# Gated experts in single blocks of 128 rows, each with its own load and split of weights in three parts

## The chip, the core and the metric

The kernel runs on one core of one Trainium2 chip. The metric is the device time of one execution in microseconds (us). The engines are PE (TensorE), ACT (ScalarE), DVE (VectorE), POOL (GpSimd) and SP (SyncE); each works through its own queue in order and waits on semaphores. DMA transfers are issued from the queues of SP, ACT and POOL and are carried by 16 DMA engines.

## The reference

Two layers of graph network, attention and mixture of experts on 1250 nodes of 768 features, in float32. The change is in the last mixture of experts (`_L1_ffn_ref`): 16 gated experts, of which each node takes two.

```python
scores = jax.nn.softmax(xf @ gate_w.T, axis=-1)
topw, topi = jax.lax.top_k(scores, 2)
comb = zeros((1250, 16)).at[arange(1250)[:, None], topi].set(topw)
h = jax.nn.silu(einsum('td,eid->tei', xf, w1)) * einsum('td,eid->tei', xf, w3)   # 256 hidden
h = h * comb[:, :, None]
y = einsum('tei,edi->td', h, w2)
```

Evaluated on its inputs, the reference sends these numbers of rows to the 16 experts: 130, 279, 128, 134, 172, 108, 143, 178, 90, 100, 179, 87, 144, 234, 138, 256. They add up to 2500 = 2 x 1250.

## The kernel before

The program is a chain of stages, each a block of code for all engines with a barrier at its end. The last of them are: the router (`router_stage` "r1") gives each (node, choice) a row number in a table in HBM, `expert_rows`, so that the rows of one expert stand together; the shared expert; `scatter_stage` writes the nodes into the table by indirect DMAs; `block_stage` "e1" runs the experts over the table in place; `combine_stage` gathers two rows for each node, weights and adds them.

Rows are handed out in **groups** of 256 (`GROUP`): an expert with n rows takes n/256 groups, rounded up, and the rest of its last group is left as it stands. A group is two **blocks** of 128 rows. The experts' weights come group by group: one load of `e_w` columns 0 to 3071 (w1 and w3, 1536 KB; "w" in the semaphores) and one of columns 3072 to 4607 (w2, 768 KB; "v"), into one of two buffers. float32 products are made of three passes over rounded parts, so ACT copies each weight part to `e_wh` (`weights_high`, `rest_high`) and DVE subtracts to get `e_wl` (`weights_low`, `rest_low`). The group's number is read on SP from `group_expert`, a table of experts. The number of loop turns, each of two groups (four blocks), is known on the chip (`more_quads`).

For each block j: SP loads `e_x` (384 KB); PE transposes it (`turn_x`), ACT and DVE split it (`e_xh`, `e_xl`); PE makes 18 matmuls of 512 columns (`product`); ACT takes the sigmoid (`e_sg`), DVE multiplies twice (`e_hid`); PE transposes the hidden values (`turn_hidden`), ACT and DVE split them (`e_hh`, `e_hl`); PE makes 12 matmuls of 384 columns (`result`); ACT copies to `e_y` and issues the store of 384 KB. PE is written one block ahead: a step is turn_hidden(j-1), turn_x(j+1), product(j), result(j-1). The split of the next group's wide part stands on ACT and DVE in the first block of a group, ahead of that block's sigmoid and `e_hid`; the narrow part's stands in the second block, behind them.

The layer-0 experts ("e0", not gated) use the same `block_stage` with 8 experts. At the program's start `expert_rows` is cleared by stores of 1536 KB, 512 rows each, issued by ACT in `linear_attention_stage`.

Of the kernel before, what the change touches and what calls it, by code (L numbers as in the profile page):

```python
# [22 lines left out]
P = 128  # L23
# [13 lines left out]
NG1 = (2 * T // GROUP + 16 + 1) // 2 * 2  # L37
# [152 lines left out]
def linear_attention_stage(k, w_kv, w_q, rows_dram):  # L190
# [15 lines left out]
    with ExitStack() as ctx:  # L206
# [36 lines left out]
        with nc.Block(no_gpsimd_drain=True) as block:  # L243
# [61 lines left out]
            def _(act):  # L305
# [16 lines left out]
                for n in range(2 * TILES):  # L322
                    if n in (1, TILES + 1):
                        weights_high(n // TILES + 1)
                    act.wait_ge(s["kv_low"], n + 1)
                    nc.scalar.activation(low[:, n % 2, :], low[:, n % 2, :], ACT.Exp).then_inc(s["kv_exp"], 1)
                    if n < NG1 // 2:

                        act.dma_start(blocks[:, 4 * n:4 * n + 4, :], zeros[:].unsqueeze(1).broadcast_to([P, 4, D])).then_inc(cleared, 16)
# [8 lines left out]
                act.wait_ge(cleared, 16 * (NG1 // 2))  # L338
# [544 lines left out]
def router_stage(k, name, E, rw_dram, rb_dram, renormalise, comb_dram, NG):  # L883
# [9 lines left out]
    with ExitStack() as ctx:  # L893
# [25 lines left out]
        with nc.Block(no_gpsimd_drain=True) as block:  # L919
# [10 lines left out]
            @block.gpsimd  # L930
            def _(pool):
                nc.gpsimd.memset(before[:], 0.0).then_inc(consts, 1)
                pool.wait_ge(consts, 1)

                nc.gpsimd.affine_select(out=before[:], in_=before[:], compare_op=ALU.is_ge, fill=1.0, base=0,
                                        pattern=[[-1, NT]], channel_multiplier=1).then_inc(consts, 1)
                pool.wait_ge(consts, 2)
                nc.gpsimd.iota(thr[:], [[GROUP, TILES]], base=0, channel_multiplier=0,
                               allow_small_or_imprecise_dtypes=True).then_inc(consts, 1)
                pool.wait_ge(consts, 3)  # L940
                nc.gpsimd.iota(bidx[:], [[1, NG]], base=0, channel_multiplier=0,
                               allow_small_or_imprecise_dtypes=True).then_inc(consts, 1)
# [32 lines left out]
            def _(dve):  # L975
# [59 lines left out]
                ch.then(nc.vector.tensor_scalar(nblk[:], start[:, 0:E], float(GROUP), None, ALU.mult))  # L1035
# [129 lines left out]
def block_stage(k, name, NG, E, w_dram, rows_dram, gated):  # L1165
# [8 lines left out]
    W1 = FC * 512 if gated else WC // 2  # L1174
    KH = 2
    s = {n: k.sem(f"{name}_{n}") for n in (
        "x_turned", "x_high", "x_split", "w_high", "w_split", "v_high", "v_split", "h_done", "sig", "u1", "hidden", "h_turned",
        "h_high", "h_split", "y_done", "y_out")}
    used = s["h_done" if gated else "y_done"]
    xl, wl, vl, st = ([k.sem(f"{name}_{n}{h}") for h in range(2)] for n in ("x_in", "w_in", "v_in", "stored"))  # L1180
    with ExitStack() as ctx:
# [7 lines left out]
        if gated:  # L1189
            sg = k.sb(f"{name}_sg", [P, 256], ctx=ctx)  # L1190
            hid = k.sb(f"{name}_hid", [P, 2, 256], ctx=ctx)
            hhi = k.sb(f"{name}_hh", [P, KH, P], F32R, ctx=ctx)
            hlo = k.sb(f"{name}_hl", [P, KH, P], F32R, ctx=ctx)

# [18 lines left out]
        with nc.Block(no_gpsimd_drain=True) as block:  # L1213
# [18 lines left out]
            def _(pe):  # L1232
# [7 lines left out]
                def product(b):  # L1240

                    pe.wait_ge(s["x_split"], b.j + 1)
                    if b.opens:
                        pe.wait_ge(s["w_split"], b.g + 1)
                    if gated:
                        ge(pe, s["hidden"], b.j - 1)
                        for f in range(FC):
                            mm = three_passes(nc, ps[:, 2 + b.x, :], (xhi[:, b.x, f, :], xlo[:, b.x, f, :]),
                                              (whi[:, b.w, 512 * f:512 * f + 512], wlo[:, b.w, 512 * f:512 * f + 512]),
                                              f == 0, f == FC - 1)  # L1250
                        mm.then_inc(s["h_done"], 1)
                    else:
                        ge(pe, s["y_out"], b.j - 1)
                        for f in range(FC):
                            if D * f == W1 and b.opens:
                                pe.wait_ge(s["v_split"], b.g + 1)
                            for q in range(2):
                                c0 = D * f + HALF * q
                                mm = three_passes(nc, ps[:, 2 + 2 * b.x + q, 0:HALF], (xhi[:, b.x, f, :], xlo[:, b.x, f, :]),
                                                  (whi[:, b.w, c0:c0 + HALF], wlo[:, b.w, c0:c0 + HALF]), f == 0, f == FC - 1)  # L1260
                        mm.then_inc(s["y_done"], 1)

                def turn_hidden(b):
                    pe.wait_ge(s["hidden"], b.j + 1)
                    ge(pe, s["h_split"], b.j)
                    for f in range(KH):
                        mm = nc.tensor.transpose(ps[:, 4, P * f:P * f + P], hid[:, b.x, P * f:P * f + P], k.ident[:])
                    mm.then_inc(s["h_turned"], 1)

                def result(b):  # L1270
                    pe.wait_ge(s["h_split"], b.j + 1)
                    pe.wait_ge(s["v_split"], b.g + 1)
                    ge(pe, s["y_out"], b.j)
                    for f in range(KH):
                        for q in range(2):
                            c0 = W1 + D * f + HALF * q
                            mm = three_passes(nc, ps[:, 5 + q, 0:HALF], (hhi[:, f, :], hlo[:, f, :]),
                                              (whi[:, b.w, c0:c0 + HALF], wlo[:, b.w, c0:c0 + HALF]), f == 0, f == KH - 1)
                    mm.then_inc(s["y_done"], 1)

                def step(b):
                    if gated and not b.first:
                        turn_hidden(b.before())
# [3 lines left out]
                    if gated and not b.first:  # L1287
                        result(b.before())
                turn_x(Block(0, 0))
                b = run(pe, step)  # L1290
                if gated:
                    turn_hidden(b)
                    result(b)

            @block.scalar
            def _(act):
# [16 lines left out]
                def hidden_high(b):  # L1313
                    act.wait_ge(s["h_turned"], b.j + 1)
                    ge(act, s["y_done"], b.j)
                    nc.scalar.activation(hhi[:].rearrange("p f n -> p (f n)"), ps[:, 4, 0:256], ACT.Copy).then_inc(s["h_high"], 1)

                def y_out(b):
                    act.wait_ge(s["y_done"], b.j + 1)
                    ge(act, st[b.x], 16 * b.g)  # L1320
                    c = 5 if gated else 2 + 2 * b.x
# [5 lines left out]
                def step(b):  # L1327
                    if gated and not b.first:
                        hidden_high(b.before())
# [4 lines left out]
                    if gated:  # L1334
                        act.wait_ge(s["h_done"], b.j + 1)
                        ge(act, s["u1"], b.j)
                        nc.scalar.activation(sg[:], ps[:, 2 + b.x, 0:256], ACT.Sigmoid).then_inc(s["sig"], 1)
                    if not b.opens and not b.last_group:
                        rest_high(b.next_group())
                    if not gated:  # L1340
                        y_out(b)
                    elif not b.first:
                        y_out(b.before())
# [4 lines left out]
                if gated:  # L1348
                    hidden_high(b)
                    y_out(b)  # L1350
# [5 lines left out]
            def _(dve):  # L1356
# [16 lines left out]
                def hidden_low(b):  # L1373
                    dve.wait_ge(s["h_high"], b.j + 1)
                    nc.vector.tensor_tensor(hlo[:].rearrange("p f n -> p (f n)"), ps[:, 4, 0:256],
                                            hhi[:].rearrange("p f n -> p (f n)").bitcast(F32), ALU.subtract).then_inc(s["h_split"], 1)

                def step(b):
                    if gated and not b.first:
                        hidden_low(b.before())  # L1380
# [4 lines left out]
                    if gated:  # L1385
                        dve.wait_ge(s["sig"], b.j + 1)
                        nc.vector.tensor_tensor(hid[:, b.x, :], ps[:, 2 + b.x, 0:256], sg[:], ALU.mult).then_inc(s["u1"], 1)
                        dve.wait_ge(s["u1"], b.j + 1)
                        nc.vector.tensor_tensor(hid[:, b.x, :], ps[:, 2 + b.x, 256:512], hid[:, b.x, :], ALU.mult)\
                            .then_inc(s["hidden"], 1)  # L1390
# [5 lines left out]
                b = run(dve, step)  # L1396
                if gated:
                    hidden_low(b)


def routed_bias_stage(k, eb_dram, comb_dram, E):
# [3 lines left out]
    with ExitStack() as ctx:  # L1405
        eb = k.sb("rb_b", [E, D], ctx=ctx)
        ct = k.sb("rb_comb", [E, TP], ctx=ctx)
        with nc.Block(no_gpsimd_drain=True) as block:
# [16 lines left out]
            def _(dve):  # L1425
                for o in range(FC):
# [3 lines left out]
                    nc.vector.tensor_tensor(xo, xo, ps[:, g:g + CH, 0:CW], ALU.add).then_inc(out, 1)  # L1430


def flow_attention_stage(k, w_qk, b_qk, w_v, b_v, x_keep):
# [19 lines left out]
    with ExitStack() as ctx:  # L1453
# [16 lines left out]
        acc = k.sb("fa_acc", [P, 2 * FC], ctx=ctx)  # L1470
# [1345 lines left out]
def program(nc, a, out):  # L2816
    with ExitStack() as ctx:
# [20 lines left out]
        rows = nc.dram_tensor("expert_rows", (NG1 * GROUP, D), F32, kind="Internal").ap()  # L2838
# [20 lines left out]
        router_stage(k, "r0", 8, a["L0_router_w"], a["L0_router_b"], True, comb0, NG0)  # L2859
        scatter_stage(k, "s0", rows)  # L2860
        block_stage(k, "e0", NG0, 8, a["L0_experts"], rows, False)
# [23 lines left out]
        router_stage(k, "r1", 16, a["L1_gate_w"], None, False, None, NG1)  # L2885
        shared_expert_stage(k, a["L1_sw13"], a["L1_sw2"])
        scatter_stage(k, "s1", rows)
        block_stage(k, "e1", NG1, 16, a["L1_experts"], rows, True)
# [68 lines left out]
```

## Time and profile before

| | |
|---|---|
| median of 3 runs | 3418.83 us (3417.61 to 3419.79) |
| profiled execution | 3419.33 us |
| its span, first to last instruction | 3417.5 us |
| mean granted TensorE clock | 0.885 of 2.4 GHz |
| PE, DVE, ACT, POOL busy | 81%, 46%, 24%, 8% of the span |
| bytes moved by DMA | 314.16 MB, mean 92 GB/s |

Busy shares are over a span of some thirty stages with different limits. The stage e1 begins with its first load at 3029.79 us and the indirect DMAs of the stage behind it begin near 3363 us, so it fills about a tenth of the span. KB are of 1024 bytes, MB and GB are decimal, as in the profile.

### The profile page before, as it was taken

What the parts mean: (1) busy time and instruction counts of PE and PEld (TensorE: products, weight loads), DVE (VectorE), ACT (ScalarE), POOL (GpSimd) and SP (SyncE); (2) the same over time, 40 slices, a digit from 0 to 9 for tenths busy, and PEclk for the clock granted to TensorE, in tenths of its full rate; (3) what the DMA queues carried; (4) which work ended last, traced back from release to release, by engine and by line L of the source; (5) the groups of instructions that cost most, each with busy time, mean ns of one, the idle gap of its engine ahead of it and who ended that gap; (6) DMA issues with size and microseconds to landing.
All of it is one profiled execution on the core that took longest, in us unless ns stands there. A gap on an engine that the chain in (4) does not pass through costs nothing. (4 is left out here: it accounts for less than half of the span.)

```text
span 3417.5 us, 33039 instructions
## 1 busy us (share of the span) xinstructions
PE 2779.7 (81%) x12314; PEld 2152.4 (63%) x12314; DVE 1567.5 (46%) x2432; ACT 835.8 (24%) x1175; POOL 259.5 (8%) x251
## 2 busy tenths in 40 slices
PE   5996979896299669999999699977945967938884
PEld 4984555694299538776777455546943547627773
DVE  4358874314155443132344488852136443125554
ACT  2110121201255213201222344422102112124551
POOL 0000000000200300000000133310002100010002
PEclk9998989996599769979999899997977978969996
DMA  5400012200688402001033422014220001076655
GB/s 176 169 24 3 15 65 92 92 10 1 193 284 288 154 1 89 28 11 52 28 111 94 124 61 61 31 50 115 61 68 15 0 1 56 17 224 223 230 203 159
DMA packets 112415, 314.16 MB, mean 92 GB/s; under 512 B 42805, under 2 KB 52686, under 8 KB 102976
## 3 DMA queue, kind: packets, MB, share of 16 engines
q1 hardware_dynamic: 71556, 224.26, 20.3%
q10 hardware_dynamic: 22816, 57.44, 4.5%
q0 software_dynamic: 17920, 30.81, 3.5%
q8 instruction: 80, 1.31, 0.2%
q14 instruction: 43, 0.34, 0.0%
HBM read 215.33 MB, written 97.05 MB: 91 GB/s over the span
## 5 line engine op out<-in xcount | busy, mean ns | idle before, releaser
L2118 PE MATMUL ps<-g_p,g_h 125*128 125x418 f32 x960 | 341.2, 516 | 25.8 <-DVE g_p L2216 25.8
L2118 PEld LDWEIGHTS ps<-g_p,g_h 125*128 125x128 f32 x960 | 182.5, 190 | 182.3 <-issue 182.1
L1140 PE MATMUL ps<-e_wh,e_xh 128*128 128x384 f32 (+1 forms) x600 | 222.8, 371 | 0.4 <-DVE e_wl L1359 0.4
L1140 PE MATMUL ps<-e_wh,e_xl 128*128 128x384 f32 (+1 forms) x600 | 215.8, 360 | 0.0
L1140 PE MATMUL ps<-e_wl,e_xh 128*128 128x384 f32 (+1 forms) x600 | 215.6, 359 | 0.0
L1369 DVE TENSOR_TENSOR e_xl<-ps,e_xh 128x768 fp32r<-128x768 f32 x68 | 65.1, 958 | 216.2 <-ACT e_xh L1310 216.2
L1237 PE MATMUL ps<-ident,e_x 128*128 128x128 f32 x408 | 60.1, 287 | 114.3 <-DMA e_x<-expert_rows 114.3
L1140 PE MATMUL ps<-w_hi,h_hi 128*125 128x384 f32 x320 | 113.7, 355 | 43.0 <-DVE w_lo L2705 43.0
L2393 PE MATMUL ps<-g_p,normed 125*128 125x418 f32 x360 | 129.4, 521 | 19.5 <-DVE g_p L2572 19.5
L2209 DVE SCALAR_TENSOR_TENSOR ps<-g_rows,g_logits,normed 125x418 f32<-125x418 f32 x120 | 127.4, 1071 | 22.1 <-ACT normed L2139 10.5
L562 PE MATMUL ps<-hot_src,hot_dst 125*125 125x418 f16 x588 | 125.5, 370 | 2.9 <-DVE hot_dst L506 2.8
L687 PE MATMUL ps<-counts,x 125*128 125x418 f32 x360 | 126.7, 514 | 0.0
L1237 PEld LDWEIGHTS ps<-ident,e_x 128*128 128x128 f32 x408 | 50.4, 148 | 116.5 <-DMA e_x<-expert_rows 115.4
L1359 DVE TENSOR_TENSOR e_wl<-e_w,e_wh 128x3072 fp32r<-128x3072 f32 (+1 forms) x34 | 101.4, 2982 | 46.3 <-ACT e_wh L1300 46.3
L1140 PEld LDWEIGHTS ps<-e_wh,e_xl 128*128 128x128 f32 x600 | 114.4, 191 | 9.7
L1140 PEld LDWEIGHTS ps<-e_wh,e_xh 128*128 128x128 f32 x600 | 115.1, 192 | 8.6 <-issue 0.7
L1140 PEld LDWEIGHTS ps<-e_wl,e_xh 128*128 128x128 f32 x600 | 115.2, 192 | 8.1
L2189 POOL TENSOR_TENSOR normed<-normed,g_p 125x418 f32<-125x418 f32 x108 | 109.7, 1016 | 123.0 <-DVE g_p L2216 119.2
L2393 PEld LDWEIGHTS ps<-g_p,normed 125*128 125x128 f32 x360 | 69.1, 192 | 79.0 <-issue 59.2
L505 DVE TENSOR_SCALAR hot_src<-index_row,edge_float 125x1254 f16<-125x1254 f16 x196 | 106.7, 544 | 25.6 <-PE ps L555 23.9
L1140 PE MATMUL ps<-attT_lo,la_hi 128*125 128x384 f32 x360 | 104.0, 344 | 12.5 <-DVE attT_lo L345 12.3
L1140 PE MATMUL ps<-w_lo,h_hi 128*125 128x384 f32 x320 | 111.5, 349 | 0.0
(432 smaller groups left out, 6019.5 us busy)
## 6 DMA issues: line engine op xcount, KB each, us to landing
e_w<-in_L_experts SPq DMA_DIRECT2D x32, 1152.0 KB, 6.2
e_w<-in_L_experts SPq DMA_DIRECT2D x18, 1536.0 KB, 7.2
e_x<-expert_rows SPq DMA_DIRECT2D x68, 384.0 KB, 5.1
expert_rows<-e_y ACTq DMA_DIRECT2D x68, 384.0 KB, 3.5
expert_rows<-la_zeros ACTq DMA_DIRECT2D x13, 1536.0 KB, 15.2
e_w<-in_L_experts SPq DMA_DIRECT2D x18, 768.0 KB, 5.0
h<-normed SPq DMA_DIRECT2D x48, 209.0 KB, 1.9
h_tile<-h SPq DMA_DIRECT2D x10, 1000.0 KB, 5.6
```

Of the source, the lines that this page charges most:

```text
L505: nc.vector.tensor_scalar(hs[:, u, :], idx[:], ef[:, 0, bass.ds(e, 1)], None, ALU.is_equal)
L562: mm = nc.tensor.matmul(ps[0:NT, b + c, 0:CW], hd[:, u, :], hs[:, u, cols(c)], start=False, stop=False, skip_group_check=True)
L687: mm = nc.tensor.matmul(ps[:, 3 * (f % 2) + c, 0:CW], k.x_node[:, t, P * f:P * f + P], k.counts[:, t, cols(c)], start=(t == 0), stop=(t == ...
L1140: mm = nc.tensor.matmul(out, lhs[a], rhs[b], start=(start and m == 0), stop=(stop and m == 2))
L1237: mm = nc.tensor.transpose(ps[:, f // 3, P * (f % 3):P * (f % 3) + P], x[:, b.x, P * f:P * f + P], k.ident[:])
L1359: nc.vector.tensor_tensor(wlo[:, b.w, 0:W1], w[:, b.w, 0:W1], whi[:, b.w, 0:W1].bitcast(F32), ALU.subtract)\
L1369: nc.vector.tensor_tensor(xlo[:, b.x, :, :].rearrange("p (b f) n -> p b (f n)", b=2), ps[:, 0:2, 0:3 * P], xhi[:, b.x, :, :].rearrange("p ...
L2118: mm = nc.tensor.matmul(ps[:, f, 0:CW], h_sb[:, i % 2, t, P * f:P * f + P], pr[:, n % 2, t, :], start=(t == 0), stop=(t == TILES - 1))
L2189: nc.gpsimd.tensor_tensor(sm[:, n % 2, :], sm[:, n % 2, :], pr[:, n % 2, t, :], ALU.add)\
L2209: nc.vector.scalar_tensor_tensor(out=t1(m), in0=rows[0:NT, i, 0, cols(c)], scalar=k.al[:, t, i:i + 1], in1=t2[:, m % 2, :], op0=ALU.add, o ...
L2393: mm = nc.tensor.matmul(ps[:, f, 0:CW], h_sb[:, i % HB, t, P * f:P * f + P], pr[:, n % 2, t, :], start=(t == 0), stop=(t == TILES - 1))
```

## The change

`GROUP` stays for layer 0. For layer 1 the router hands out rows in units of 128 (its new argument `size`), so a block has its own expert. `block_stage` keeps only the plain experts and e1 runs a new `gated_block_stage`, in which every block loads and splits its own weights in three parts of 1536 columns, 768 KB each: a (first half of the wide part), b (second half), v (w2). Each part has two buffers, semaphores of its own, and its own place in each engine's step. The loop turn is two blocks. Half a product (9 matmuls) waits for a, the other half for b.

```diff
-NG1 = (2 * T // GROUP + 16 + 1) // 2 * 2
+NG1 = (2 * T // P + 16 + 1) // 2 * 2
+SLOTS = max(NG0 * GROUP, NG1 * P)
...
-                    if n < NG1 // 2:
+                    if n < SLOTS // (4 * P):
...
-                nc.gpsimd.iota(thr[:], [[GROUP, TILES]], base=0, channel_multiplier=0,
+                nc.gpsimd.iota(thr[:], [[size, TILES]], base=0, channel_multiplier=0,
...
+    PART = {"a": (slice(0, WA), al), "b": (slice(WA, W1), bl), "v": (slice(W1, WC), vl)}
...
+                def part_in(b, n):
+                    part, landed = PART[n]
+                    e = sp.value_load(k.group_expert[0:1, bass.ds(b.j, 1)], min_val=0, max_val=E - 1)
+                    ge(sp, s[n + "_split"], b.j - 1)
+                    sp.dma_start(w[:, b.x, part], w_dram[bass.ds(e, 1), :, part].rearrange("e p n -> (e p) n")).then_inc(landed[b.x], 16)
...
+                def step(b):
+                    if not b.end:
+                        part_in(b.second(), "a")
+                        x_in(b.second())
+                        part_in(b.second(), "b")
+                    if not b.last:
+                        part_in(b.next(), "v")
...
+                    for f in range(FC):
+                        if f == 0:
+                            pe.wait_ge(s["a_split"], b.j + 1)
+                        if 512 * f == WA:
+                            pe.wait_ge(s["b_split"], b.j + 1)
...
+                def high(b, n):
+                    part, landed = PART[n]
+                    act.wait_ge(landed[b.x], 16 * (b.i + 1))
+                    ge(act, s["y_done" if n == "v" else "h_done"], b.j - 1)
+                    nc.scalar.activation(whi[:, b.x, part], w[:, b.x, part], ACT.Copy).then_inc(s[n + "_high"], 1)
...
-        acc = k.sb("fa_acc", [P, 2 * FC], ctx=ctx)
+        acc = part[:].rearrange("p i c -> p (i c)")[:, 0:2 * FC]
...
-        rows = nc.dram_tensor("expert_rows", (NG1 * GROUP, D), F32, kind="Internal").ap()
+        rows = nc.dram_tensor("expert_rows", (SLOTS, D), F32, kind="Internal").ap()
...
-        router_stage(k, "r1", 16, a["L1_gate_w"], None, False, None, NG1)
+        router_stage(k, "r1", 16, a["L1_gate_w"], None, False, None, NG1, P)
...
-        block_stage(k, "e1", NG1, 16, a["L1_experts"], rows, True)
+        gated_block_stage(k, "e1", NG1, 16, a["L1_experts"], rows)
```

(`b.next()` is the block behind b, `b.second()` the one behind that, in the same buffers as b.) On SP, the loop turn held four blocks of rows (`e_x`) and two loads of two parts for two groups. It was:

```order
L1225 DMA e_x<-expert_rows 128x768
...
L1219 DMA e_w<-in_L_experts 128x3072
L1221 ISA
L1221 DMA e_w<-in_L_experts 128x1536
L1225 ISA
L1225 DMA e_x<-expert_rows 128x768
```

Now one block is this, part a, rows, part b, part v (L1438 is `part_in`, L1436 its reading of `group_expert`):

```order
L1438 DMA e_w<-in_L_experts 128x1536
L1432 ISA
L1432 DMA e_x<-expert_rows 128x768
L1436 TENSOR_LOAD group_expert
L1436 ISA x2
L1438 ISA
L1438 DMA e_w<-in_L_experts 128x1536
L1436 ISA
L1436 TENSOR_LOAD group_expert
L1436 ISA x2
L1438 ISA
L1438 DMA e_w<-in_L_experts 128x1536
```

So the loads of weights went from two in two blocks to three in each block, and the rows of a block now stand between the parts. On DVE the first block of a group was this in the loop (`e_hl` and `e_xl` are the splits of hidden values and rows):

```order
L1375 TENSOR_TENSOR e_hl<-ps,e_hh 128x256
...
L1369 TENSOR_TENSOR e_xl<-ps,e_xh 128x768
...
L1359 TENSOR_TENSOR e_wl<-e_w,e_wh 128x3072
...
L1387 TENSOR_TENSOR e_hid<-ps,e_sg 128x256
L1389 TENSOR_TENSOR e_hid<-ps,e_hid 128x256
```

Now every block is this on DVE (b of the next block, then v of this one and a of the next but one):

```order
L1576 TENSOR_TENSOR e_hl<-ps,e_hh 128x256
...
L1570 TENSOR_TENSOR e_xl<-ps,e_xh 128x768
L1565 TENSOR_TENSOR e_wl<-e_w,e_wh 128x1536
...
L1586 TENSOR_TENSOR e_hid<-ps,e_sg 128x256
L1588 TENSOR_TENSOR e_hid<-ps,e_hid 128x256
L1565 TENSOR_TENSOR e_wl<-e_w,e_wh 128x1536
```

One split of 1536 columns stands ahead of `e_hid` where one of 3072 stood, and two stand behind it. ACT's step has the same shape:

```order
L1525 ACTIVATE e_hh<-ps 128x256
L1517 REGISTER_ALU
L1519 ACTIVATE e_xh<-ps 128x768
L1514 ACTIVATE e_wh<-e_w 128x1536 x2
L1544 ACTIVATE e_sg<-ps 128x256
L1514 ACTIVATE e_wh<-e_w 128x1536
L1425 REGISTER_ALU
L1530 ACTIVATE e_y<-ps 128x768
L1533 ISA
L1533 DMA expert_rows<-e_y 128x768
```

The two copies ahead of the sigmoid are b of the next block and v of this one; each waits for its load to land.

## Rows read from the trace of the kernel before

**Rows 1.** Operations that write or read the hidden tile (count, durations, first and last start).

```profile
L1267 PE MATMUL ps<-ident,e_hid x72: 270/272/472, 3055.5 to 3354.2; 128*128 128x128 f32 x72
```

**Rows 2.** Busy time by stretch, for most of the stage: length, engines, PEclk, DMA share, GB/s.

```profile
3060.00:3330.00 270.00, 231.96 (x1192) 202.33 (x1191) 147.15 (x156) 135.75 (x157) 0.00 (x0) 0.97 0.63 221
```

**Rows 3.** Timeline of two blocks of one group: start, duration, instruction, [idle before it <- releaser].

```profile
3221.26 0.38 PE L1267 MATMUL ps<-ident,e_hid 128*128 128x128 f32 x2
...
3221.55 0.81 ACT L1322 ACTIVATE e_y<-ps 128x768 f32<-128x768 f32 x1 [0.43 <-PE ps L1140]
...
3222.06 0.47 PE L1140 MATMUL ps<-e_wh,e_xh 128*128 128x512 f32 x1
...
3223.30 0.39 ACT L1316 ACTIVATE e_hh<-ps 128x256 fp32r<-128x256 f32 x1 [0.94 <-ACT e_y L1322]
...
3224.27 2.78 ACT L1300 ACTIVATE e_wh<-e_w 128x3072 fp32r<-128x3072 f32 x1
...
3226.26 0.33 PE L1140 MATMUL ps<-e_wh,e_hh 128*128 128x384 f32 x1
...
3227.08 3.36 DVE L1359 TENSOR_TENSOR e_wl<-e_w,e_wh 128x3072 fp32r<-128x3072 f32 x1 [1.70 <-ACT e_wh L1300]
...
3228.20 0.34 PE L1140 MATMUL ps<-e_wh,e_hl 128*128 128x384 f32 x1
...
3230.35 0.42 DVE L1387 TENSOR_TENSOR e_hid<-ps,e_sg 128x256 f32<-128x256 f32 x1
...
3231.28 0.44 PE L1267 MATMUL ps<-ident,e_hid 128*128 128x128 f32 x2 [2.75 <-DVE e_hid L1389]
```

**Rows 4.** Waits from 3060 to 3330 us: total, times, longest.

```profile
PE ps L1267 <- DVE e_hid L1389: 38.0, 15, 2.8
```

**Rows 5.** ACT's groups of instructions from 3060 to 3330 us: busy, mean ns | idle before.

```profile
L1310 ACT ACTIVATE e_xh<-ps 128x768 fp32r<-128x768 f32 x31 | 25.1, 810 | 6.2 <-PE ps L1237 6.1
L1305 ACT ACTIVATE e_wh<-e_w 128x1536 fp32r<-128x1536 f32 x16 | 23.6, 1478 | 0.0
L1316 ACT ACTIVATE e_hh<-ps 128x256 fp32r<-128x256 f32 x31 | 11.9, 385 | 44.2 <-PE ps L1267 32.2 <-ACT e_y L1322 11.9
```

**Rows 6.** DVE's groups of instructions in the same stretch.

```profile
L1369 DVE TENSOR_TENSOR e_xl<-ps,e_xh 128x768 fp32r<-128x768 f32 x31 | 29.7, 958 | 16.6 <-ACT e_xh L1310 16.6
L1364 DVE TENSOR_TENSOR e_wl<-e_w,e_wh 128x1536 fp32r<-128x1536 f32 x16 | 28.1, 1758 | 7.9 <-ACT e_wh L1305 7.9
L1389 DVE TENSOR_TENSOR e_hid<-ps,e_hid 128x256 f32<-128x256 f32 x31 | 13.1, 424 | 1.1
```

**Rows 7.** Busy time by stretch: loads before the first product; clearing stores; layer-0 experts.

```profile
3032.00:3046.00 14.00, 1.91 (x8) 1.51 (x9) 2.93 (x2) 4.83 (x3) 0.00 (x0) 0.50 0.97 401
930.00:1130.00 200.00, 200.00 (x1207) 199.10 (x1205) 101.74 (x59) 104.89 (x86) 0.00 (x0) 0.99 0.81 278
60.00:100.00 40.00, 40.00 (x230) 40.00 (x229) 16.19 (x26) 11.51 (x15) 0.00 (x0) 1.00 0.97 372
```

**Rows 8.** DMA queues from 3060 to 3330 us (packets, MB, share of 16 engines), and one issue.

```profile
q1 hardware_dynamic: 8771, 47.42, 50.7%
q10 hardware_dynamic: 4464, 12.19, 12.6%
...
e_w<-in_L_experts SPq DMA_DIRECT2D x15, 768.0 KB, 4.9
```

**Rows 9.** Timeline of the stage's start.

```profile
3029.79 0.34 SPq L1219 DMA_DIRECT2D e_w<-in_L_experts  x1
...
3038.95 1.54 PE L1237 MATMUL ps<-ident,e_x 128*128 128x128 f32 x6 [53.89 <-DMA e_x<-expert_rows]
...
3047.53 0.77 PE L1140 MATMUL ps<-e_wh,e_xh 128*128 128x512 f32 x1 [0.36 <-DVE e_wl L1359]
```

**Rows 10.** The router's comparison table: durations of its two uses and their shapes.

```profile
L1033 DVE TENSOR_TENSOR r_past<-r_bidx,r_start x2: 297/438/578, 860.2 to 2825.9; 1x144 f32<-1x144 f32 x1, 1x416 f32<-1x416 f32 x1
```

**Rows 11.** Busy time in one short stretch behind an idle of PE.

```profile
3070.00:3075.00 5.00, 2.84 (x12) 2.51 (x13) 3.07 (x5) 1.98 (x3) 0.00 (x0) 0.78 0.27 87
```

More of the change, by code:

```diff
@@ L337, in _ @@
                         weights_high(KV + p + 2)
-                act.wait_ge(cleared, 16 * (NG1 // 2))
+                act.wait_ge(cleared, 16 * (SLOTS // (4 * P)))
             @block.vector
@@ L880, in _, with router_stage @@
                 roots(2)
-def router_stage(k, name, E, rw_dram, rb_dram, renormalise, comb_dram, NG):
+def router_stage(k, name, E, rw_dram, rb_dram, renormalise, comb_dram, NG, size):
     nc, ps = k.nc, k.ps
@@ L1034, in _ @@
                                                 start[0:1, 1:E + 1].unsqueeze(1).broadcast_to([1, NG, E]), ALU.is_ge))
-                ch.then(nc.vector.tensor_scalar(nblk[:], start[:, 0:E], float(GROUP), None, ALU.mult))
+                ch.then(nc.vector.tensor_scalar(nblk[:], start[:, 0:E], float(size), None, ALU.mult))
                 ch.step(nc.vector.tensor_reduce(bex[:], past[:], AX_X, ALU.add))
@@ L1162, in next_group, with block_stage @@
         return Block(self.i, 2) if self.w == 0 else Block(self.i + 1, 0)
-def block_stage(k, name, NG, E, w_dram, rows_dram, gated):
+def block_stage(k, name, NG, E, w_dram, rows_dram):
     nc, ps = k.nc, k.ps
     WC = FC * D
-    W1 = FC * 512 if gated else WC // 2
-    KH = 2
+    W1 = WC // 2
     s = {n: k.sem(f"{name}_{n}") for n in (
-        "x_turned", "x_high", "x_split", "w_high", "w_split", "v_high", "v_split", "h_done", "sig", "u1", "hidden", "h_turned",
-        "h_high", "h_split", "y_done", "y_out")}
-    used = s["h_done" if gated else "y_done"]
+        "x_turned", "x_high", "x_split", "w_high", "w_split", "v_high", "v_split", "y_done", "y_out")}
+    used = s["y_done"]
     xl, wl, vl, st = ([k.sem(f"{name}_{n}{h}") for h in range(2)] for n in ("x_in", "w_in", "v_in", "stored"))
@@ L1188, in block_stage @@
         y = k.sb(f"{name}_y", [P, 2, D], ctx=ctx)
[L1189 to L1193, printed above, removed]
         def run(eng, step):
@@ L1244, in product @@
                         pe.wait_ge(s["w_split"], b.g + 1)
[L1245 to L1274, printed above, removed]
+                    ge(pe, s["y_out"], b.j - 1)
@@ L1275, in result @@
+                    for f in range(FC):
+                        if D * f == W1 and b.opens:
+                            pe.wait_ge(s["v_split"], b.g + 1)
                         for q in range(2):
-                            c0 = W1 + D * f + HALF * q
-                            mm = three_passes(nc, ps[:, 5 + q, 0:HALF], (hhi[:, f, :], hlo[:, f, :]),
-                                              (whi[:, b.w, c0:c0 + HALF], wlo[:, b.w, c0:c0 + HALF]), f == 0, f == KH - 1)
+                            c0 = D * f + HALF * q
+                            mm = three_passes(nc, ps[:, 2 + 2 * b.x + q, 0:HALF], (xhi[:, b.x, f, :], xlo[:, b.x, f, :]),
+                                              (whi[:, b.w, c0:c0 + HALF], wlo[:, b.w, c0:c0 + HALF]), f == 0, f == FC - 1)
@@ L1279, in result @@
                     mm.then_inc(s["y_done"], 1)
                 def step(b):
-                    if gated and not b.first:
-                        turn_hidden(b.before())
                     if not b.last:
@@ L1286, in step @@
                     product(b)
-                    if gated and not b.first:
-                        result(b.before())
                 turn_x(Block(0, 0))
[L1290 to L1293, printed above, removed]
+                run(pe, step)
             @block.scalar
@@ L1311, in x_high @@
                                          ACT.Copy).then_inc(s["x_high"], 1)
[L1313 to L1316, printed above, removed]
                 def y_out(b):
@@ L1320, in y_out @@
                     ge(act, st[b.x], 16 * b.g)
-                    c = 5 if gated else 2 + 2 * b.x
+                    c = 2 + 2 * b.x
                     nc.scalar.activation(y[:, b.x, :].rearrange("p (b n) -> p b n", b=2), ps[:, c:c + 2, 0:HALF],
@@ L1327, in step @@
                 def step(b):
-                    if gated and not b.first:
-                        hidden_high(b.before())
                     if not b.last:
@@ L1333, in step @@
                         weights_high(b.next_group())
[L1334 to L1337, printed above, removed]
                     if not b.opens and not b.last_group:
                         rest_high(b.next_group())
[L1340 to L1343, printed above, removed]
+                    y_out(b)
                 x_high(Block(0, 0))
@@ L1347, in _ @@
                 b = run(act, step)
-                if gated:
-                    hidden_high(b)
-                    y_out(b)
                 for h in range(2):
@@ L1371, in x_low @@
                                             ALU.subtract).then_inc(s["x_split"], 1)
[L1373 to L1376, printed above, removed]
                 def step(b):
-                    if gated and not b.first:
-                        hidden_low(b.before())
                     if not b.last:
@@ L1384, in step @@
                         weights_low(b.next_group())
[L1385 to L1390, printed above, removed]
                     if not b.opens and not b.last_group:
@@ L1395, in _ @@
                 rest_low(Block(0, 0))
-                b = run(dve, step)
-                if gated:
-                    hidden_low(b)
+                run(dve, step)
 def routed_bias_stage(k, eb_dram, comb_dram, E):
@@ L1430, in _, with __init__, next, before @@
                     nc.vector.tensor_tensor(xo, xo, ps[:, g:g + CH, 0:CW], ALU.add).then_inc(out, 1)
+class Single:
+    def __init__(self, i, m, end=False):
+        self.i, self.m = i, m
+        self.j, self.x = 2 * i + m, m
+        self.first = isinstance(i, int) and i == 0 and m == 0
+        self.end, self.last = end, end and m == 1
+    def next(self):
+        return Single(self.i, 1) if self.m == 0 else Single(self.i + 1, 0)
+    def before(self):
+        return Single(self.i, 0) if self.m == 1 else Single(self.i - 1, 1)
+    def second(self):
+        return Single(self.i + 1, self.m)
@@ L2858, in program @@
         norm_stage(k, "ln1")
-        router_stage(k, "r0", 8, a["L0_router_w"], a["L0_router_b"], True, comb0, NG0)
+        router_stage(k, "r0", 8, a["L0_router_w"], a["L0_router_b"], True, comb0, NG0, GROUP)
         scatter_stage(k, "s0", rows)
-        block_stage(k, "e0", NG0, 8, a["L0_experts"], rows, False)
+        block_stage(k, "e0", NG0, 8, a["L0_experts"], rows)
         combine_stage(k, "c0", rows)
```

170 lines of the change are left out of this document (added).

## Prediction

> **What bounds the kernel now.** The change touches one stage, e1, so I read that stage and not the shares over the span. First its length: the tile view of the hidden values has one turn_hidden per block, two transposes each; 72 of them are 36 blocks, and the first and the last start 3055.5 and 3354.2 us [rows 1]. 35 steps in 298.7 us are 8.53 us a block. Next, who is full: in 270 us of it PE is busy 232, DVE 147, ACT 136, and the DMA engines 63% at 221 GB/s [rows 2]. Nobody is full, so a wait sets the pace, and the timeline of a pair of blocks shows which [rows 3]. The second block of a group begins its step at 3221.26 and its last matmul starts at 3228.20; with 0.17 us for that one (12 of them start between 3226.26 and 3228.20) PE's own work is 7.1 us a block. Then PE idles 2.75 us until `e_hid`, which stands on DVE behind the wide split of 3.36 us, itself late because ACT's copy of 2.78 us began only at 3224.27. The list of waits finds this 15 times, 38.0 us in all [rows 4]: once in each group. So now a pair costs two times 7.1 plus about 2.7, some 17 us, and the transfers have a third of their time free.
>
> **How many blocks.** 36 blocks are 18 groups; from the counts, groups of 256 are 17 (two each for 279, one for each other expert, 256 exactly one), made even. In units of 128 the counts give 2, 3, 1, 2, 2, 1, 2, 2, 1, 1, 2, 1, 2, 2, 2, 2 = 28, already even. Eight blocks go. Two experts stand exactly on an edge (128 and 256 rows); one row more in either would make 30 blocks. In the reference no row whose second and third expert score nearly alike has one of these two as its third, so I take 28.
>
> **The price of a new block, engine by engine.** With every block alike, I ask of each resource what it needs for one.
>
> PE: the same instructions, 7.1 us.
>
> DVE: three splits of 1536 columns at 1.758, the rows' split at 0.958, three operations of 256 columns at 0.424 (the hidden split has the same shape as the two products) [rows 6]: 5.27 + 0.96 + 1.27 = 7.5 us. The split of the weights, 5.1 us in two blocks before, is now paid in each.
>
> ACT: three copies at 1.478, 0.81 for the rows, 0.385 twice (hidden values; the sigmoid has the same shape) [rows 5]: 6.0 us. The store adds more than its copy of 0.81: from the copy's start at 3221.55 to the next start at 3223.30, with the hidden values long turned, ACT is held 1.75 us [rows 3], the issue of the DMA among it. Sum 7.7 us, less some 0.1 where starts overlap: 7.6.
>
> DMA: three parts of 786 KB (decimal), rows in and result out of 393 each: 3.146 MB a block, against 1.966 now. What rate? Three bounds. With the queue kept full before the first product, 401 GB/s [rows 7]: 7.85 us. With loads and large stores together while the program clears the table, 372 GB/s at a share of 0.97 [rows 7]: 8.46 us. From the stage itself, where transfers start from an empty queue: SP's queue moved 47.42 MB in 50.7% of 270 us, 346 GB/s of busy time, ACT's 12.19 MB in 12.6%, 358 [rows 8]; so 2.753/346 and 0.393/358 are 7.96 + 1.10 = 9.06 us. Layer 0's experts ran at 278 GB/s, 11.3 us for a block, but there PE was busy 200 of 200 us [rows 7], so it shows what PE asked for and no ceiling; I keep it as the far end.
>
> Transfers are thus the dearest, 7.85 to 9.06, over ACT and DVE at 7.5 to 7.6. Do they get asked for early enough to stay full? Follow part b: the load for block j+2 is issued when b of block j is split, in DVE's step j-1, and its copy on ACT stands in step j+1: two steps, 15 us or more, less a copy and a split of 3.2, leave 12 for a load that now lands 4.9 us after its issue [rows 8]. Parts a and v come out the same (a: issued at the end of DVE's step j-2, copied behind the sigmoid of step j, less 3.2). So some 7 us of backlog fit, and the queue need not run dry. I take 8.6 us: between 8.46 and 9.06, nearer to the row at 372, which is a full queue with stores in it as this will be.
>
> What stands behind the late loads then: ACT's sigmoid is queued behind the copies of b and v, so a late load delays `e_hid`, and PE waits at the same place as now, but about 1.5 us in each block in place of 2.7 in every second. Idles of that size cost the clock less: behind one of over 2 us the granted clock of the next stretch was 0.78 of 2.4 GHz, that is half of it ran at the 1.2 GHz level [rows 11], and the stage as a whole has 0.97 [rows 2]. I price no change.
>
> **The front.** The first load is issued at 3029.79, the rows of block 0, third in the queue with 2.753 MB up to their end, are transposed at 3038.95, and the first product starts at 3047.53, waiting for the wide split [rows 9]. 2.753 MB at 401 GB/s are 6.9 us, so 2.3 are start-up. Now the order is rows 0, a, b, v, rows 1, and PE turns rows 1 ahead of product 0: 3.146 MB, 7.85 + 2.3 after the first issue, 3039.9, plus 1.54 for six transposes at the half clock [rows 9]: 3041.5. Part a is split by then (it lands at 3035, copy 1.5, split 1.8). The front is 6.0 us shorter. The tail behind the last turn_hidden is unchanged.
>
> **The small edits.** The router's table grows from 416 to 576 elements on one partition; 144 and 416 took 297 and 578 ns [rows 10], so 0.17 us here and as much in the sum over it: +0.3. Clearing takes 9 stores where it took 13, 6 MB less, in a stretch where PE is busy 40 of 40 us [rows 7]: PE hides it, worth nothing either way; uncovered, 4 x 1.57 MB at 372 would be 17 us of gain. The shared `acc` columns move no instruction. The loop's branch comes every second block, on queues that have backlog; nothing.
>
> **Sum**, from the profiled execution, 3419.3 us (span 3417.5 and 1.8 around it; the median is 3418.8, half a us less): turn_hidden first to last was 298.7, will be 27 x 8.6 = 232.2, so -66.5; front -6.0; router +0.3: -72.2, that is 3347.
>
> **A rule against the change.** A load of 768 KB lands 4.9 us after its issue, and queued loads follow each other at 401 GB/s [rows 7, 8]: the start-up of one hides under the other. The Trainium skill, page "DMA: Bandwidth & Descriptors", gives (section "Anatomy of one DMA", measured on POOL's path) about 2.0 us and then 436 GB/s for one DMA, and asks (section "Bandwidth") for 1 MiB or more in each; the change goes from 1536 to 768 KB. If every DMA paid that by itself, an estimate from the page is 3 x 3.8 + 2 x 2.9 = 17.2 us a block, and the kernel would be near 3580. The burst of the rows, with four of its six loads under 1 MiB, speaks against it.
>
> **Rivals.** T is 3419.3 - (298.7 + 6.0 - 0.3) + 27p for a step of p us.
> (A) The forecast: transfers set p, 8.0 to 9.4, 3331 to 3369. 50%.
> (B) Transfers keep up and ACT and DVE set it: p 7.5 to 8.0, at 7.6 3320. For: 401 GB/s is in the trace. Against: not yet with a store running in each block. 22%.
> (C) The in-order queues lose more than any resource: one late part holds ACT, then sigmoid, `e_hid`, PE and the next issue on SP, and PE's idles drop the clock. p 9.4 to 11.2, at 10 3385. For: the present stage loses 1.4 us a block to just such an order with nobody full. Against: the split ahead of `e_hid` is halved, and two buffers leave 7 us of slack. 18%.
> (D) Slower: every load pays its start-up, since SP waits in order for a split before the next part. Three loads of 4.9 us [rows 8], one behind the other, are 14.7 us: 3512. It decides from p = 304.4/27 = 11.27 us, or 279 GB/s. For: 221 and 278 are all that any stage of experts has sustained. Against: in both the queue had gaps. 8%. The strip around 11.27, no change: 2%.
> That the count of blocks does not fall is excluded by the counts; 30 blocks would add 17.
>
> **Numbers.** The likeliest case gives 3347. The range, 3318 to 3390 (p 7.5 to 10.2), holds A, nearly all of B and over half of C: 8 in 10. A measurement here can tell about 0.2%, 7 us. Faster 0.90, same 0.02, slower 0.08.
>
> **What would show it.** In the profile after: 56 transposes of hidden values, some 232 us from first to last; three loads of 768 KB in each block; a DMA share above 0.9 and near 366 GB/s in the stage; ACT's copies waiting for `e_w` to land; the first product about 6 us sooner after the first load. If instead the share stays near 0.85 with steps of 7.6 us, B is right; if PE's clock in the stage falls below 0.9, C. I would be wrong above all in the rate that loads and stores reach together.

## The result and the profile after

The changed kernel took 3316.4 us, median of 3 runs (3312.79 to 3317.69), against 3418.83: a ratio of 0.9694, 95% interval 0.9675 to 0.9713. It is faster, as forecast, but by 102 us where 72 were forecast, and the time lies 1.6 us below the range. The profiled execution took 3317.69 us (span 3315.9), 101.6 less than the one of before.

Two rows answer to [rows 1] and [rows 9]: the transposes of hidden values in the tile view, and the stage's first load in the timeline.

```profile
L1481 PE MATMUL ps<-ident,e_hid x56: 270/272/331, 3053.6 to 3252.9; 128*128 128x128 f32 x56
...
3033.25 0.33 SPq L1432 DMA_DIRECT2D e_x<-expert_rows  x1
```

56 transposes are 28 blocks, as the counts said. From first to last they take 199.3 us in place of 298.7: 7.38 us a step, not 8.6. From the first load to the first of them it is 20.4 us in place of 25.7. The stage began 3.5 us later, and the rest behind the last one is 63.0 in place of 63.3. The account: -99.4 - 5.3 + 3.5 - 0.3 = -101.5.

Busy time by stretch, first a part near the start and then most of the stage (columns as in [rows 2]), then the DMA queues from 3070 to 3230 us as in [rows 8], with issues and their median time to landing:

```profile
3080.00:3100.00 20.00, 20.00 (x108) 17.47 (x108) 19.66 (x21) 17.59 (x21) 0.00 (x0) 1.00 1.02 418
...
3060.00:3240.00 180.00, 176.32 (x925) 152.81 (x924) 171.77 (x172) 152.46 (x170) 0.00 (x0) 1.00 1.02 418
```

```profile
q1 hardware_dynamic: 12266, 58.43, 88.8%
q10 hardware_dynamic: 3103, 8.50, 13.3%
...
e_w<-in_L_experts SPq DMA_DIRECT2D x64, 768.0 KB, 10.7
```

The DMA engines went from a share of 0.63 to 1.02 and from 221 to 418 GB/s. In 180 us at 418 GB/s fit 23.9 blocks of 3.146 MB, 7.53 us each. A load of 768 KB lands 10.7 us after its issue instead of 4.9: that is the backlog. PE's clock is full.

The mean of 7.38 us mixes two rates, as the second product of blocks 1, 9 and 27 shows:

```profile
3053.11 0.42 DVE L1588 TENSOR_TENSOR e_hid<-ps,e_hid 128x256 f32<-128x256 f32 x1
...
3110.45 0.42 DVE L1588 TENSOR_TENSOR e_hid<-ps,e_hid 128x256 f32<-128x256 f32 x1
...
3245.40 0.42 DVE L1588 TENSOR_TENSOR e_hid<-ps,e_hid 128x256 f32<-128x256 f32 x1
```

The first eight steps take 7.17 us each, close to PE's own 7.1, with PE busy without a gap although the transfers run at 418 GB/s already; it fits that the loads issued ahead cover them. The next 18 take 7.50 each, which is what the bytes ask for. The last takes 6.33, with nothing left to load.

One step in the timeline, PE's matmuls left out but for the transposes:

```profile
3155.33 1.49 ACT L1514 ACTIVATE e_wh<-e_w 128x1536 fp32r<-128x1536 f32 x1 [0.31 <-DMA e_w<-in_L_experts]
...
3155.54 0.42 DVE L1588 TENSOR_TENSOR e_hid<-ps,e_hid 128x256 f32<-128x256 f32 x1
...
3155.88 3.42 DVE L1565 TENSOR_TENSOR e_wl<-e_w,e_wh 128x1536 fp32r<-128x1536 f32 x2
...
3156.42 0.38 PE L1481 MATMUL ps<-ident,e_hid 128*128 128x128 f32 x2
...
3159.14 2.86 ACT L1514 ACTIVATE e_wh<-e_w 128x1536 fp32r<-128x1536 f32 x2
```

`e_hid` ends at 3155.96 and the transposes start at 3156.42 without an idle in brackets: the wait of 2.75 us of [rows 3] is gone. Who waits now, from 3060 to 3240 us (total, times, longest):

```profile
ACT e_hh L1525 <- ACT e_y L1530: 18.8, 24, 1.0
...
ACT e_wh L1514 <- DMA e_w<-in_L_experts: 7.7, 19, 0.5
...
PE ps L1461 <- DMA e_x<-expert_rows: 3.3, 11, 0.4
```

```profile
SPq L1438 <- DVE e_wl L1565: 75.5, 59, 1.9
```

No wait for `e_hid` [rows 4] is left in the list. PE waits only for rows to land, and the copies of the weights wait for their loads, half a microsecond at a time. The longest total is that of ACT behind its own copy and store of the result; it stands in the run with fewer loads below as well, at a step of 7.14 us, so it does not set the step. SP waits 75.5 of the 180 us for a buffer to come free, with loads already queued.

### The profile page after: what moved, and what is told of

It reads as the page before. It is cut to its first block and busy times, and to the rows that moved or that the text cites. A ratio compares the mean times of both kernels' runs of the same rounds, so it can differ in the third digit from the quotient of the medians.

```text
span 3315.9 us, 32816 instructions
## 1 busy us (share of the span) xinstructions
PE 2721.4 (82%) x12010; PEld 2096.2 (63%) x12010; DVE 1596.0 (48%) x2448; ACT 857.0 (26%) x1191; POOL 258.9 (8%) x251
## 5 line engine op out<-in xcount | busy, mean ns | idle before, releaser
L1141 PE MATMUL ps<-e_wh,e_xh 128*128 128x384 f32 (+1 forms) x552 | 200.8, 364 | 0.0
L1141 PE MATMUL ps<-e_wh,e_xl 128*128 128x384 f32 (+1 forms) x552 | 195.4, 354 | 0.0
L1141 PE MATMUL ps<-e_wl,e_xh 128*128 128x384 f32 (+1 forms) x552 | 195.0, 353 | 0.0
L1565 DVE TENSOR_TENSOR e_wl<-e_w,e_wh 128x1536 fp32r<-128x1536 f32 x84 | 145.0, 1752 | 11.9 <-ACT e_wh L1514 11.8
L1514 ACT ACTIVATE e_wh<-e_w 128x1536 fp32r<-128x1536 f32 x84 | 122.0, 1488 | 12.9 <-DMA e_w<-in_L_experts 12.9
L1141 PE MATMUL ps<-w_hi,h_lo 128*125 128x384 f32 x320 | 111.6, 349 | 0.0
L1141 PEld LDWEIGHTS ps<-e_wh,e_xl 128*128 128x128 f32 x552 | 104.5, 189 | 7.0
L1141 PEld LDWEIGHTS ps<-e_wl,e_xh 128*128 128x128 f32 x552 | 104.9, 190 | 5.8
L1141 PEld LDWEIGHTS ps<-e_wh,e_xh 128*128 128x128 f32 x552 | 104.8, 190 | 5.6
L563 PEld LDWEIGHTS ps<-hot_src,hot_dst 125*125 125x125 f16 x588 | 71.4, 142 | 57.6 <-DVE hot_dst L507 43.1
```

What stands on the lines that cost most here:

```text
L563: mm = nc.tensor.matmul(ps[0:NT, b + c, 0:CW], hd[:, u, :], hs[:, u, cols(c)], start=False, stop=False, skip_group_check=True)
L1141: mm = nc.tensor.matmul(out, lhs[a], rhs[b], start=(start and m == 0), stop=(stop and m == 2))
L1514: nc.scalar.activation(whi[:, b.x, part], w[:, b.x, part], ACT.Copy).then_inc(s[n + "_high"], 1)
L1565: nc.vector.tensor_tensor(wlo[:, b.x, part], w[:, b.x, part], whi[:, b.x, part].bitcast(F32), ALU.subtract)\
```

## Experiments

The theory after the result: in the steady stage the transfers set the step, at the rate of a queue that never runs empty, 418 GB/s with stores in it, not 366. The rival: DVE, busy 95% of the stretch, sets it, and the full transfers are a coincidence. A second question is how much of the gain is the order on DVE and ACT and how much the number of blocks. Steps below are always first to last transpose of hidden values, by one less than the blocks; ratios are to the kernel before on the same chip. Of the edits only the main lines are shown.

**Old unit, new stage.** The router hands out groups of 256 again and both blocks of a group load their weights; a loop turn is one group.

```diff
-        router_stage(k, "r1", 16, a["L1_gate_w"], None, False, None, NG1, P)
+        router_stage(k, "r1", 16, a["L1_gate_w"], None, False, None, NG1, GROUP, 1)
...
-    e = sp.value_load(k.group_expert[0:1, bass.ds(b.j, 1)], ...)
+    e = sp.value_load(k.group_expert[0:1, bass.ds(b.i, 1)], ...)
```

> The new stage with the router's old unit: 17 groups of 256, so 34 blocks in place of 28, each still loading and splitting its own weights. If the step is set by what one block asks of the transfers (3.146 MB at 418 GB/s, 7.52 us), the step stays 7.4 to 7.5 and the kernel is six steps longer than the changed one, 45 us: near 3361. If much of the gain came from the shorter list of blocks in another way (fewer distinct rows touched, less clearing), the step itself changes.

Measured: 3362.76 us (ratio 0.984, 0.9817 to 0.9862).

```profile
L1481 PE MATMUL ps<-ident,e_hid x68: 270/272/332, 3050.4 to 3294.8; 128*128 128x128 f32 x68
```

34 blocks, 244.4/33 = 7.41 us a step. The step belongs to the stage, not to the list of blocks; six blocks are worth 45 us.

**Order alone.** The kernel before, with the wide split moved behind the hidden products on DVE (shown), and its copy behind the sigmoid on ACT:

```diff
-                    if b.opens and not b.last_group:
+                    if b.opens and not b.last_group and not gated:
                         weights_low(b.next_group())
...
                             .then_inc(s["hidden"], 1)
+                    if gated and b.opens and not b.last_group:
+                        weights_low(b.next_group())
```

> The kernel before, with nothing changed but the place of the wide split: on ACT and DVE it stands behind the sigmoid and the hidden products of the first block of a group, not ahead of them. 36 blocks, old loads. If the old step of 8.53 us was 7.1 of PE plus the wait for the hidden values behind that split, it falls to 7.1 to 7.4: 35 x 1.2 to 1.4 us less, 3370 to 3378. If something else (landing of the wide load) held it, it stays near 3419.

Measured: 3368.69 us (ratio 0.9864, 0.9843 to 0.9885).

```profile
L1267 PE MATMUL ps<-ident,e_hid x72: 270/272/331, 3047.6 to 3296.1; 128*128 128x128 f32 x72
...
3070.00:3230.00 160.00, 160.00 (x856) 141.42 (x855) 104.81 (x113) 95.02 (x113) 0.00 (x0) 1.00 0.78 280
```

248.5/35 = 7.10 us, with PE busy 160 of 160: what PE needs by itself. So about 50 us of the change's 99 lie in the place of one split and its copy, with no smaller block at all. The other 49 are eight blocks at 7.1 us, 57 us, less what the transfers take back, 27 x 0.28 = 7.6 us.

**Two parts.** The wide part whole, in the place of a: one load of 1536 KB, one copy and one split of 3072 columns, behind the hidden products.

```diff
-    PART = {"a": (slice(0, WA), al), "b": (slice(WA, W1), bl), "v": (slice(W1, WC), vl)}
+    PART = {"a": (slice(0, W1), al), "v": (slice(W1, WC), vl)}
```

> The changed kernel with two parts in place of three: the wide part is loaded, copied and split whole (1536 KB, 3072 columns), behind the sigmoid and the hidden products. Same 28 blocks, bytes and columns. If the transfers set the step, it stays within 0.2 us of 7.4 as long as the queue stays full: 3316 to 3322. If the fine parts are what keeps the queue full and the engines in step, a step grows by 0.5 us or more: over 3330.

Measured: 3310.97 us (ratio 0.9691, 0.967 to 0.9712), with a step of 201.4/27 = 7.46 us at 420 GB/s. The changed kernel and this one were then run together on one chip, five rounds each.

> The changed kernel once more, beside the two-part version on one chip. Theory: the transfers set the step, so cutting the wide part in two buys nothing: the two agree within 0.2%, and the steps are 7.4 and 7.4 to 7.5. If the cut matters, this one is faster by over 7 us. Its trace also shows how far the start of the stage moves from one execution to the next with the same program: if the 3.5 us by which the changed kernel reached the stage later were noise, the first load lies elsewhere now.

> The two-part version of the changed kernel beside it on the same chip: the same within 0.2% if the transfers set the step; slower by over 7 us if the finer parts carry some of the gain.

Measured: three parts 3308.7 us (3305.42 to 3314.11), two parts 3315.64 (3309.73 to 3322.59); steps 198.5/27 = 7.35 and 202.6/27 = 7.50. 6.9 us apart, 0.2%: at the edge of what can be told, and the first runs of the two, which were not made together, stood the other way round. By the steps the third part is worth 2 to 4 us; it is not where the gain is. It lies in the first steps: by the starts of `e_hid` the third and fifth take 9.04 and 8.11 us with two parts (7.13 and 6.99 with three), while the later ones are no longer than with three.

**Less to load.** The third part is loaded for the first two blocks only, and ACT's copies of it no longer wait for a later load:

```diff
-                    if not b.last:
+                    if b.first:
                         part_in(b.next(), "v")
```

> The changed kernel, with the third part (w2) loaded for the first two blocks only; its copies and splits stay, on old data, so the results of later blocks are not the experts'. 2.36 MB a block in place of 3.146. If the transfers set the step (theory), it falls to the next resource, DVE at about 7.2 us of busy time or PE at 7.1: 5 to 11 us less, 3305 to 3311. If DVE sets it already (rival), nothing changes, 3314 to 3318.

Measured: 3303.69 us (3300.52 to 3316.05); 192.8/27 = 7.14 us a step. The times overlap those of the changed kernel; the steps tell, since its own two profiles differ by 0.03 us.

```profile
L1481 PE MATMUL ps<-ident,e_hid x56: 270/272/331, 3043.9 to 3236.7; 128*128 128x128 f32 x56
...
3070.00:3230.00 160.00, 160.00 (x850) 140.73 (x849) 156.48 (x158) 139.78 (x156) 0.00 (x0) 1.00 0.86 312
```

The queue is no longer full, PE is, and the step is PE's. DVE and ACT do all their work in it, busy 98% and 87%.

**Less for DVE.** All loads, but the third part's split is 64 columns wide:

```diff
+                    if n == "v" and not (isinstance(b.j, int) and b.j < 2):
+                        part = slice(W1, W1 + 64)
```

> The changed kernel, with DVE's split of the third part cut to 64 of 1536 columns from the third block on (the results of those blocks are not the experts'); all loads stay. About 1.6 us less of DVE in each step. If the transfers alone set the step (theory), it stays 7.4 to 7.5. If DVE shares in setting it (rival: it is busy 95% of the stage), the step falls to 7.1 to 7.2.

Measured: 3310.62 us (one run); 198.9/27 = 7.37 us a step.

```profile
L1481 PE MATMUL ps<-ident,e_hid x56: 270/272/330, 3047.9 to 3246.8; 128*128 128x128 f32 x56
...
3070.00:3230.00 160.00, 156.61 (x818) 135.45 (x816) 123.88 (x151) 135.17 (x152) 0.00 (x0) 1.00 1.02 418
```

DVE falls from 95% to 77% and nothing moves. That takes the rival away: fewer loads shorten the step, with all the work of DVE, ACT and PE in place, and less work on DVE does not. In the steady stage the transfers set it.

**Both.**

> Both cuts together: third part loaded for two blocks only and its DVE split narrow (later blocks' results are not the experts'). With transfers at 2.36 MB and DVE at about 5.4 us a step, only PE and ACT are left. Theory: PE's 7.1 us is the floor, so 7.10 to 7.15, no better than with the loads cut alone (7.14). If DVE held that run, the step falls below 7.1.

Measured: 192.3/27 = 7.12 us a step, PE busy 160 of 160. The time was 3313.2 us, though: this execution reached the stage at 3035.01 us, the one with the loads alone cut at 3023.43. With one run each, only the steps compare.

**One more load, one more store.** 393 KB more in each block, once read and once written:

```diff
+                    sp.dma_start(x2[:, b.x, :], rows_dram[bass.ds(b.j * P, P), :]).then_inc(xl[b.x], 16)
```

```diff
+                    act.dma_start(again[bass.ds(b.j * P, P), :], y[:, b.x, :]).then_inc(st[b.x], 16)
```

> The changed kernel, with the rows of each block loaded twice, the second time into a tile that nobody reads: 3.539 MB a block, 393 KB more, all of it loads. Theory: a full queue moves loads and stores at 418 GB/s, so a step grows by 0.94 us to about 8.45 where transfers set it. By the price that the forecast leaned to, 346 GB/s for SP's queue, it would grow by 1.14.

> The changed kernel, with the result of each block stored twice, the second time into a table of its own in HBM: 393 KB more, all of it stores, and one more issue on ACT's queue. Theory: stores cost what loads cost, 0.94 us a step, to about 8.45. If loads and stores hinder each other, as the forecast feared, the step grows by clearly more, 1.2 us or over, and the rate falls below 400 GB/s.

Measured: 3332.38 and 3334.3 us (one run each). The row of 3070 to 3230 us, for the load (with PE's wait for rows) and for the store:

```profile
PE ps L1463 <- DMA e_x<-expert_rows: 22.5, 19, 1.3
...
3070.00:3230.00 160.00, 137.51 (x717) 118.68 (x716) 137.28 (x133) 122.08 (x133) 0.00 (x0) 1.00 1.02 417
```

```profile
3070.00:3230.00 160.00, 138.91 (x722) 119.57 (x721) 139.33 (x134) 120.58 (x133) 0.00 (x0) 1.00 1.02 420
```

3.539 MB at these rates are 8.49 and 8.43 us, 0.96 and 0.90 more than 7.53. From first to last transpose the steps are 225.1/27 = 8.34 and 221.1/27 = 8.19, 0.96 and 0.81 more. A store costs no more than a load, and doubling either leaves the rate where it was. Neither reaches the 1.14 us that 346 GB/s would ask for.

## Why the prediction was wrong

**Right: what bounded the kernel before.** The pair of blocks as two times 7.1 us plus one wait behind the wide split is what the run with the order alone shows: 7.10 us a step once the split is moved.

**Right: 28 blocks,** and transfers as the dearest resource of a new block, with 3.146 MB and enough backlog that the queue never runs dry.

**Wrong: the rate, "I take 8.6 us: between 8.46 and 9.06".** The step is 7.5 us in the steady stage and 7.38 over all; the term 27 x 8.6 = 232.2 us measured 199.3, so that -66.5 us came out as -99.4. Of these 33 us, 27 x (8.6 - 7.53) = 29 are the rate, 366 GB/s taken and 418 measured; the rest are the first eight steps, at PE's pace, and the last. That the transfers set the step was right behind those eight. Case (B)'s time came nearest (3317 at its lower end, 7.5 us), but not its mechanism. The prediction named the joint rate of loads and stores as its weakest point. Neither row that I leaned on shows that rate.

The first, 372 GB/s, I read as "loads and large stores together". (It is the row of 60 to 100 us in [rows 7]; that of 930 to 1130 is layer 0's experts, the label has the two the other way round.) The same stretch of the kernel before in four pieces, then one piece of it more closely, the store queue of the last two pieces, the burst of loads at the stage's start without its ends, and 2 us of the stage with load and store at once:

```profile
60.00:70.00 10.00, 10.00 (x59) 10.00 (x58) 5.88 (x8) 4.76 (x5) 0.00 (x0) 1.00 0.83 311
70.00:80.00 10.00, 10.00 (x59) 10.00 (x58) 3.66 (x7) 1.75 (x4) 0.00 (x0) 1.00 1.00 346
80.00:90.00 10.00, 10.00 (x59) 10.00 (x58) 3.53 (x7) 1.93 (x4) 0.00 (x0) 1.00 1.03 415
90.00:100.00 10.00, 10.00 (x59) 10.00 (x58) 3.12 (x6) 3.07 (x3) 0.00 (x0) 1.00 1.03 417
...
68.00:76.00 8.00, 8.00 (x47) 8.00 (x46) 3.40 (x7) 1.58 (x3) 0.00 (x0) 1.00 1.00 312
...
q10 hardware_dynamic: 2783, 8.30, 102.6%
...
3036.00:3044.00 8.00, 1.54 (x6) 1.14 (x6) 0.96 (x1) 3.47 (x3) 0.00 (x0) 0.50 1.01 422
...
3190.00:3192.00 2.00, 2.00 (x10) 1.67 (x9) 1.09 (x2) 2.00 (x2) 0.00 (x0) 1.00 1.02 289
```

The mean of 372 holds an empty start (next to nothing moves before 62 us) and one load, 1.18 MB, which crosses the stores at 68 to 76 us and with which the rate falls to 312. From 80 us on there are stores alone, 8.30 of 8.32 MB, at 416 GB/s. Likewise the 401 GB/s that gave the lower bound is a burst of loads alone with both its ends; without them it is 422. So the plateaus stood there, and 3.146/0.416 = 7.56 us would have been close. But each is of one direction, and the stretches with both, 312 and 289 GB/s, point the other way. That a mixture holds 418 is shown only by the runs after the change.

The second, 346 and 358 GB/s of busy time per queue [rows 8], took the busy share as work. In the changed kernel the same two queues move 58.43 MB in 88.8% of 160 us, 411 GB/s, and 8.50 in 13.3%, 399. For SP's queue the figure is 350 in the run with the order alone, 353 and 349 in the two that load the third part for two blocks only, and 411 only where the queue stays full. That the busy time of a transfer on an empty queue holds its start-up would fit this; no run splits it.

**Wrong: where PE waits.** The prediction had late loads hold ACT and `e_hid`, and PE waiting "at the same place as now", about 1.5 us in each block. PE waits for the rows of the next block instead, 0.4 us at most, and still there, some 1.2 us in each block, when these are loaded twice.

**Wrong, without effect: the floors of ACT and DVE.** I had 7.6 and 7.5 us (ACT's terms add up to 7.76 before the overlap, not 7.7); with the loads cut both keep a step of 7.14. Sums of single durations count overlaps twice: two splits in a row take 3.42 us and not 3.52, two copies 2.86 and not 2.96, and in the timeline above a split starts at 3155.88 while the product ahead of it ends at 3155.96.

**The front** gave 5.3 us for a forecast 6.0. **The router** pays 0.17 us in each of its two operations, as forecast (745 ns for the table of 576 elements). **The 3.5 us** by which the stage began later are more than any edit accounts for: in later executions the first load lies between 3019.91 and 3035.01 us for variants that differ in this stage alone, and at 3026.94 for the same program. By chance they bring the time nearer to the range; without them it would lie some 5 us below.

**The rule weighed,** of the Trainium skill's page "DMA: Bandwidth & Descriptors", section "Bandwidth", to batch DMAs to 1 MiB and more: here 768 KB loads beside 384 KB transfers run at 418 GB/s, and loads of 1536 KB in the two-part version at 420 and, run again, 417. For DMAs that queue behind each other the size did not matter between these two; case (D), which it spoke for, is excluded by the share of 1.02.

**A cheaper version?** The kernel before is beaten by its own split in another place. No variant that does all the work beats the changed kernel beyond doubt. What is left in the stage is 7.38 against PE's 7.10 us: 27 x 0.28 = 7.6 us, for a kernel that loads the weights of an expert with two blocks only once. That was not tried.

## What to carry to other kernels

When a change fills the DMA queue, price it by the steadiest stretch of the trace, not by a mean and not by bytes over busy share: cut a stretch into equal pieces, read the plateau, and look at the queues to see what is in it. Plateaus of loads alone and of stores alone priced the mixture here; that they would do so was known only after a run. Price an engine from how long a run of its instructions takes back to back, not from single durations. And before cutting work into smaller blocks, look for the one long instruction that stands in an in-order queue ahead of a short one others wait for: moving it gave half of this gain.

## What had not been expected of the hardware

With the queue kept full, loads and stores together held 417 to 420 GB/s whether stores were an eighth of the bytes or two ninths, with busy shares of 1.01 to 1.02; in the kernel before, short crossings of the two ran at 289 and 312. PE's granted clock stayed at 1.00 from 3070 to 3230 us with waits of PE of up to 0.4 us, and also, with the rows loaded twice, with 19 waits of up to 1.3 us; before, with idles of over 2 us, the stage's mean was 0.97. And the time at which programs with the same code up to it reach a stage 3030 us into them varied by some 15 us between executions, more than several of the effects here, so steps within a stage told more than total times.
